# Attention block with feed-forward on eight cores: weight load ahead of the residual, flag sums on another engine, last tile in halves

**Trace summary.** How to read it: one execution, slowest core, us unless ns; L and a number is a source line. 1 busy time by engine, 2 the same in 40 slices (tenths; PEclk the granted TensorE clock), 3 DMA queues, 4 the chain that set the end, 5 groups by cost and what they waited for, 6 DMA issues and landing times.

```text
span 137.7 us, 3000 instructions; the slowest of 8 cores (130.3 to 137.7 us)
## 1 busy us (share of the span) xinstructions
PE 116.2 (84%) x822; PEld 76.1 (55%) x824; DVE 96.6 (70%) x196; ACT 66.3 (48%) x115; POOL 47.3 (34%) x57
## 2 busy tenths in 40 slices
PE   5898999399999996899901999999999999989720
PEld 5756686387767674645400334443677687654300
DVE  3645988962888609627009569898999988999940
ACT  0859588625332170366320418698526367557300
POOL 6309098716610000000000000001626998454940
PEclk9999998888999999999995599999999999999995
DMA  3999999500003440059960000000000000010482
GB/s 108 199 291 316 319 312 307 205 12 0 0 5 79 126 179 5 0 141 231 314 233 0 0 0 7 0 0 5 2 0 10 0 0 0 0 76 0 157 307 95
DMA packets 7865, 13.91 MB, mean 101 GB/s; under 512 B 794, under 2 KB 1818, under 8 KB 7844
## 3 DMA queue, kind: packets, MB, share of 16 engines
q1 hardware_dynamic: 7844, 13.66, 32.4%
HBM read 11.29 MB, written 2.11 MB: 97 GB/s over the span
## 4 chain that ended last, share of the span: by engine, by line
PE 66%; DMA 15%; issue 5%; DVE 4%; ACT 3%; SPq 2%; POOL 1%; DVEq 0%; ACTq 0%; POOLq 0%
DMA rhs_raw<-in_L_ffn_rhs 10%; PE bank L233 8%; PE bank L235 8%; PE bank L234 8%; PE bank L1278 5%; PE bank L1290 5%; DMA wq_raw<-in_L_cond_Wq 5%; PE bank L1320 5%; PE bank L1159 2%; PE bank L1160 2%; PE bank L1239 2%; PE bank L1185 2%; PE four_banks L1263 2%; PE four_banks L1185 2%; PE bank L1186 1%
## 5 line engine op out<-in xcount | busy, mean ns | idle before, releaser
L504 POOL TENSOR_TENSOR O_lo<-ou,O_hi 128x256 fp32r<-128x256 f32 x12 | 10.0, 858 | 57.8 <-ACT O_hi L583 57.8
L570 ACT ACTIVATE pr<-four_banks 128x1024 f32<-128x1024 f32 x16 | 15.8, 1022 | 14.3 <-PE four_banks L1269 14.3
L831 DVE TENSOR_REDUCE mx<-bank 128x4 f32<-128x512 f32 x16 | 10.5, 687 | 7.1 <-PE bank L1239 7.0
L1278 PE MATMUL bank<-pr,v 128*32 128x512 f32 x64 | 9.4, 659 | 6.3 <-DVE ou L837 6.3
L233 PE MATMUL bank<-wo_hi,O_hi 128*128 128x512 f32 x32 | 13.1, 410 | 0.2 <-issue 0.2
L235 PE MATMUL bank<-wo_hi,O_lo 128*128 128x512 f32 x32 | 12.7, 396 | 0.0
L234 PE MATMUL bank<-wo_lo,O_hi 128*128 128x512 f32 x32 | 12.7, 396 | 0.0
L822 DVE TENSOR_REDUCE mx<-four_banks 128x8 f32<-128x1024 f32 x8 | 9.5, 1221 | 4.0 <-PE four_banks L1231 3.9
L588 ACT ACTIVATE sq_junk<-bank 128x512 bf16<-128x512 f32 x8 | 4.8, 597 | 11.1 <-PE bank L235 11.1
L1290 PE MATMUL bank<-pr,sums_at 128*32 128x256 f32 x128 | 9.3, 413 | 0.0
L814 DVE TENSOR_TENSOR q_lo<-bank,q_hi 128x512 fp32r<-128x512 f32 x8 | 5.3, 681 | 5.4 <-ACT q_hi L553 5.4
(11 more groups left out here) (160 smaller groups left out, 287.8 us busy)
## 6 DMA issues: line engine op xcount, KB each, us to landing
x_raw<-in_xT SPq DMA_DIRECT2D x8, 256.0 KB, 7.7
xr<-in_x SPq DMA_DIRECT2D x2, 1024.0 KB, 9.6
out<-xr SPq DMA_DIRECT2D x8, 256.0 KB, 2.8
wq_raw<-in_L_cond_Wq SPq DMA_DIRECT2D x4, 256.0 KB, 6.8
wk_raw<-in_L_cond_Wk SPq DMA_DIRECT2D x4, 256.0 KB, 9.5
wv_raw<-in_L_cond_Wv SPq DMA_DIRECT2D x4, 256.0 KB, 9.0
wo_raw<-in_L_cond_Wo SPq DMA_DIRECT2D x1, 1024.0 KB, 12.2
gain_shift<-mod_rows SPq DMA_DIRECT2D x2, 512.0 KB, 4.7
```

The source lines that it names most:

```text
L504: ns.tensor_tensor(O_lo[:, g, tok], ou[b][:, g, tok], O_hi[:, g, tok].bitcast(F32), ALU.subtract).then_inc(o_lo.of(b, i, g), 1)
L570: nc.scalar.activation(pr[:, (n4(b, g) - 1) % 2, heads, :], four_banks[:, heads, :], ACT.Exp, scale=SCALE).then_inc(ex_done, 1)
L831: nc.vector.reduce_max(columns[:, :, c % 2], bank_of("MX", b, c, t)[:, :].rearrange("p (r k) -> p r k", k=P), AX.X).then_inc(mx_red[1], 1)
L1278: last = nc.tensor.matmul(psum[r * D:(r + 1) * D, :], v[:, b, h * D:(h + 1) * D], pr[:, (n4(b, g) - 1) % 2, r, :], start=True, stop=True)
```

**Timings so far.**

| | us |
|---|---|
| time, three runs | 138.9, 139.49, 142.53 (median 139.49) |
| profiled execution, span of the slowest core (4) | 137.7 |
| spans of cores 0 to 7 | 135.8, 130.3, 136.1, 133.2, 137.7, 133.5, 137.3, 131.3 |
| PE busy, core 4 | 116.2 (84%) |
| DVE busy | 96.6 (70%) |
| ACT busy | 66.3 (48%) |
| rhs_raw load, issue to landing | 13.6 |
| share of the chain of waits: PE, DMA | 66%, 15% |
| share of the chain: DMA of rhs_raw | 10% |

**Reference program.**

```python
# x (16, 512, 512) f32; 16 heads of 32; per core B=2, S=512, E=512
q, k, v = proj(Wq), proj(Wk), proj(Wv)
scores = jnp.einsum('bhsd,bhtd->bhst', q, k) * 32 ** -0.5
scores = jnp.where(mask[None, None, :, :], -jnp.inf, scores)
attn = softmax(scores, axis=-1)
out = einsum('bhst,bhtd->bhsd', attn, v) merged @ Wo.T
rms = jnp.sqrt(jnp.mean(out * out, axis=-1, keepdims=True) + EPS)
xn = out / rms * rms_scale
shift, sc = jnp.split(silu(cond) @ Wc.T + bc, 2, axis=-1)
xn = xn * (1.0 + sc[:, None, :]) + shift[:, None, :]
# feed-forward in int8: rows of xn and columns of rhs scaled by absmax / 127
q_lhs, q_rhs = clip(round(xn / lhs_scale)), clip(round(rhs / rhs_scale))
return x + (q_lhs @ q_rhs) * lhs_scale * rhs_scale
```

**Patch.**

1. `rhs_raw` moves in memory to where `wk_hi` was; its load waits for the keys of both batches and stands right behind the load of Wo, ahead of the key blocks, the gains and the residuals. The waits for room move with it: the first output copies of batch 0 wait as before, batch 1's no longer do, and the first spread of denominators (`rdb`, which takes the place of `rhs_raw`) waits for its rounding.
2. ScalarE starts with an exponential of one column of constants.
3. The mask is read so that each partition takes four rows that follow each other (one run of 2 KB in place of four of 512 B).
4. The sum of the first 384 columns of the mask's count is made by ScalarE, in one activation with an accumulated sum; two VectorE instructions of 384 columns go, and the flag itself is made behind the gather matrix.
5. The feed-forward, the rescaling, the residual sum and the store of the last tile are made in two halves of 256 columns, with banks 0 and 1 for the halves.

```diff
@@ -50,9 +50,9 @@
 }
 BANKS = (
     (("K", 0), ("MX", 0, 0), ("MX", 0, 1), ("MX", 0, 2), ("SC", 0, 0), ("MX", 0, 3), ("SC", 0, 1), ("SC", 0, 2),
-        ("SC", 0, 3), ("SC", 1, 0), ("SC", 1, 1), ("SC", 1, 2), ("SC", 1, 3),),
+        ("SC", 0, 3), ("SC", 1, 0), ("SC", 1, 1), ("SC", 1, 2), ("SC", 1, 3), ("FL", 0),),
     (("MX", 0, 0), ("MX", 0, 1), ("MX", 0, 2), ("SC", 0, 0), ("MX", 0, 3), ("V", 0), ("SC", 0, 1), ("SC", 0, 2),
-        ("SC", 0, 3), ("SC", 1, 0), ("SC", 1, 1), ("SC", 1, 2), ("SC", 1, 3),),
+        ("SC", 0, 3), ("SC", 1, 0), ("SC", 1, 1), ("SC", 1, 2), ("SC", 1, 3), ("FL", 1),),
     (("CNT",), ("MX", 0, 0), ("MX", 0, 1), ("MX", 0, 2), ("SC", 0, 0), ("MX", 0, 3), ("SC", 0, 1), ("SC", 0, 2),
         ("SC", 0, 3), ("SC", 1, 0), ("SC", 1, 1), ("SC", 1, 2), ("SC", 1, 3), ("QT", 1, 0),),
     (("CNB",), ("MX", 0, 0), ("MX", 0, 1), ("MX", 0, 2), ("SC", 0, 0), ("MX", 0, 3), ("SC", 0, 1), ("SC", 0, 2),
@@ -61,9 +61,10 @@
     (("Q", 0, 1), ("Q", 1, 0), ("Q", 1, 1), ("MX", 1, 0, 0), ("MX", 1, 0, 2), ("MT", 0, 1), ("MX", 1, 1, 1),
         ("MX", 1, 1, 3), ("MT", 1, 0), ("MX", 1, 2, 2), ("MX", 1, 3, 0), ("MX", 1, 3, 3), ("RT", 1), ("RT", 3),
         ("RSM",), ("WO", 0, 0), ("WO", 0, 3), ("WO", 1, 2), ("QT", 0, 2), ("QT", 1, 1), ("FF", 1, 1),),
-    (("Q", 0, 2), ("K", 1), ("KT", 1), ("Q", 1, 2), ("MX", 1, 0, 1), ("MX", 1, 0, 3), ("MX", 1, 1, 0), ("PV", 0, 0),
-        ("MX", 1, 1, 2), ("MX", 1, 2, 0), ("MX", 1, 2, 1), ("MX", 1, 2, 3), ("MX", 1, 3, 2), ("MT", 1, 1), ("RT", 0),
-        ("RT", 2), ("WO", 0, 2), ("WO", 1, 1), ("WO", 1, 3), ("FF", 0, 2), ("FF", 1, 0), ("QT", 1, 3), ("FF", 1, 3),),
+    (("Q", 0, 2), ("K", 1), ("KT", 1), ("Q", 1, 2), ("MX", 1, 0, 1), ("MX", 1, 0, 3), ("MX", 1, 1, 0),
+        ("PV", 0, 0), ("MX", 1, 1, 2), ("MX", 1, 2, 0), ("MX", 1, 2, 1), ("MX", 1, 2, 3), ("MX", 1, 3, 2),
+        ("MT", 1, 1), ("RT", 0), ("RT", 2), ("WO", 0, 2), ("WO", 1, 1), ("WO", 1, 3), ("FF", 0, 2), ("FF", 1, 0),
+        ("QT", 1, 3),),
     (("Q", 0, 3), ("KT", 0), ("V", 1), ("MM",), ("MT", 0, 0), ("Q", 1, 3), ("PV", 0, 1), ("PV", 0, 2),
         ("MX", 1, 3, 1), ("PV", 0, 3), ("PV", 1, 0), ("PV", 1, 1), ("PV", 1, 2), ("PV", 1, 3), ("WO", 0, 1),
         ("WO", 1, 0), ("QT", 0, 0), ("FF", 0, 0), ("QT", 0, 1), ("FF", 0, 1), ("QT", 1, 2), ("FF", 1, 2),),
@@ -151,7 +152,7 @@
         prod = sb("prod", [P, P], F32, fs)
         prod_flag = sb("prod_flag", [P, P], F32, fs)
         left_last = sb("left_last", [P, P], F32, fs)
-        left_first = sb("left_first", [P, S - P], F32, fs)
+        left_first = sb("left_first", [P, S - P], BF16, fs)
         sums = sb("sums", [P, 8], F32, fs)
         valid = sb("valid", [P, 1], F32, fs)
         sums_at = sb("sums_at", [P, D + ROWS - 1], F32, fs)
@@ -203,13 +204,13 @@
                 operand(n, early)
 
 
+        ou = [None, sb("ou1", [P, KC, S], F32, fs)]
+        ou[0] = sb("ou0", [P, KC, S], F32, fs)
+
+        O_hi = sb("O_hi", [P, KC, S], F32R, fs)
+        O_lo = sb("O_lo", [P, KC, S], F32R, fs)
         with ExitStack() as rounding:
             rhs_raw = sb("rhs_raw", [P, KC, E], F32, rounding)
-        ou = [None, sb("ou1", [P, KC, S], F32, fs)]
-        ou[0] = sb("ou0", [P, KC, S], F32, fs)
-
-        O_hi = sb("O_hi", [P, KC, S], F32R, fs)
-        O_lo = sb("O_lo", [P, KC, S], F32R, fs)
         rdb = sb("rdb", [P, KC, S], F32, fs)
         xm = sb("xm", [P, B * ST, E], F32, fs)
         q16 = sb("q16", [P, ST, E], I16, fs)
@@ -248,6 +249,7 @@
             ones_set, zeroed, ident_set = sem("ones_set"), sem("zeroed"), sem("ident_set")
             cnt_mm, valid_set, chain, selected = sem("cnt_mm"), sem("valid_set"), sem("chain"), sem("selected")
             gathered, fl, summed = sem("gathered"), sem("fl"), sem("summed")
+            first_left = sem("first_left")
             q_mm, q_hi_cp, q_lo_cp = sem("q_mm"), sem("q_hi_cp"), sem("q_lo_cp")
             k_mm, v_mm, v_cp = ([sem(f"{n}{b}") for b in range(B)] for n in ("k_mm", "v_mm", "v_cp"))
             kn_hi_cp, kn_lo_cp = sem("kn_hi_cp"), sem("kn_lo_cp")
@@ -292,7 +294,7 @@
                     "Q": [(q_lo_cp, n4(b, c))],
                     "K": [(kn_lo_cp, b + 1)],
                     "V": [(v_cp[b], 1)],
-                    "CNT": [(fl, 2), (gathered, 1)],
+                    "CNT": [(first_left, 1)],
                     "CNB": [(valid_set, 1)],
                     "KT": [(ks_lo_cp, b + 1)],
                     "MT": [(mrow_cp, 2 * b + c + 1)],
@@ -319,7 +321,7 @@
                     sp.dma_start(raws[n][:, k, :], src[k * P:(k + 1) * P, :]).then_inc(loaded[n][k], 16)
 
                 def load_mask():
-                    sp.dma_start(mask8[:, :, :], mask.rearrange("(c p) n -> p c n", p=P)).then_inc(mask_in, 16)
+                    sp.dma_start(mask8[:, :, :], mask.rearrange("(p c) n -> p c n", c=ST)).then_inc(mask_in, 16)
 
                 def load_small():
                     sp.dma_start(cond_s[:, :], condT).then_inc(small_in, 16)
@@ -334,16 +336,13 @@
                     sp.dma_start(wo_raw[:, :, :], woT.rearrange("(k p) e -> p k e", p=P)).then_inc(loaded["wo"][0], 16)
 
                 def load_rhs():
-                    sp.wait_ge(q_mm, KC)
                     sp.wait_ge(k_mm[0], 1)
-                    sp.wait_ge(v_mm[0], 1)
+                    sp.wait_ge(k_mm[1], 1)
                     sp.dma_start(rhs_raw[:, :, :], rhsT.rearrange("(k p) e -> p k e", p=P)).then_inc(rhs_in, 16)
 
                 def load_residual(b):
                     sp.wait_ge(q_mm, B * KC)
-                    sp.wait_ge(k_mm[0], 1)
                     sp.wait_ge(k_mm[1], 1)
-                    sp.wait_ge(v_mm[0], 1)
                     sp.wait_ge(v_mm[1], 1)
                     sp.dma_start(xr[b][:, :, :], x[b].rearrange("(t p) e -> p t e", p=P)).then_inc(xr_in[b], 16)
 
@@ -396,6 +395,7 @@
                 load("wv", 3)
                 load_small()
                 load_wo()
+                load_rhs()
                 key_block(1, 2)
                 key_block(1, 0)
                 key_block(1, 3)
@@ -405,7 +405,6 @@
                 load_gains(1)
                 load_residual(0)
                 load_residual(1)
-                load_rhs()
                 store(0, 0)
                 store(0, 1)
                 store(0, 2)
@@ -413,7 +412,7 @@
                 store(1, 0)
                 store(1, 1)
                 store(1, 2)
-                store(1, 3)
+                last_store(1, 3)
 
             def gpsimd(pool):
                 def constants():
@@ -506,14 +505,10 @@
 
             def room_for_outputs(eng, b, g, copies):
 
-                if (b, g) == next(item for item in copies if item[0] == b):
-                    if b:
-                        for c in range(KC):
-                            r_round.made(eng, c)
-                    else:
-                        eng.wait_ge(q_mm, KC)
-                        eng.wait_ge(k_mm[0], 1)
-                        eng.wait_ge(v_mm[0], 1)
+                if (b, g) == copies[0]:
+                    eng.wait_ge(q_mm, KC)
+                    eng.wait_ge(k_mm[0], 1)
+                    eng.wait_ge(v_mm[0], 1)
 
             def residual_sum(eng, ns, b, t):
                 eng.wait_ge(rescaled, n4(b, t))
@@ -528,6 +523,16 @@
                         nc.scalar.activation(by_head(his[n][:, k, :]), rows_of_heads(raws[n][:, k, :]), ACT.Copy).then_inc(hi[n], 1)
                     else:
                         nc.scalar.activation(his[n][:, k, :], raws[n][:, k, :], ACT.Copy).then_inc(hi[n], 1)
+
+                def first_activation():
+                    act.wait_ge(ones_set, 2)
+                    nc.scalar.activation(sq_junk[:, 0:1], minus_half[:, :], ACT.Exp)
+
+                def keys_left():
+                    act.wait_ge(gathered, 1)
+                    act.wait_ge(fl, 1)
+                    nc.scalar.activation(left_first[:, :], bank_of("CNT")[:, 0:S - P], ACT.Copy, bias=float(S),
+                                         scale=-float(S), accum_out=sums[:, 3:4]).then_inc(first_left, 1)
 
                 def keys_high(b):
                     act.wait_ge(k_mm[b], 1)
@@ -618,6 +623,7 @@
                     act.wait_ge(rs_mm, 1)
                     nc.scalar.activation(rhs_scale[:, :], bank_of("RSM")[:, :], ACT.Copy).then_inc(rs_cp, 1)
 
+                first_activation()
                 split_hi("x0", 0)
                 split_hi("wq", 0)
                 split_hi("x0", 1)
@@ -633,6 +639,7 @@
                 split_hi("x1", 0)
                 split_hi("x1", 1)
                 split_hi("x1", 2)
+                keys_left()
                 query_high(0, 0)
                 split_hi("x1", 3)
                 query_high(0, 1)
@@ -765,16 +772,15 @@
                     dve.wait_ge(valid_set, 1)
                     nc.vector.tensor_scalar(gather[:, :], prod[:, :], valid[:, :], None, ALU.mult).then_inc(gathered, 1)
 
+                def flag_products():
+                    dve.wait_ge(chain, 1)
```

(40 more changed lines are left out.)

**Forecast.** The prediction took the kernel to be bound, where the change acts most, by the feed-forward weights' load; 6.1 + 0.4 + 0.5 = 7.0 us from 139.5 gave about 132.5, set to 132.0 us for early loads, between 129.3 and 134.8.

**Effect.** Run time went down by 6.4%.

The changed kernel takes 0.936 of the time of the kernel before (95% interval 0.930 to 0.942). Its two shortest runs took 130.25 and 130.87 us, those of the kernel before 138.9 and 139.49 us. The medians, 136.42 and 140.25 us, lie closer because that of the changed kernel counts two runs in which four and two cores ran at a granted clock of about 0.81; the ratio leaves such runs out.

The account below looks back on a forecast made before the run.

Parts of the forecast that it names:

- The load of the feed-forward weights: Middle: issued some 30 us ahead of use, it lands in time; TensorE's 6.3 us wait goes.
- the slow clock: TensorE behind the wait: 4.86 us of work at half clock takes about half, a further 2.3 us gained.
- The loss that was feared: Rival: slow clock falls elsewhere, key blocks queue behind the 1 MB load; 4 us given back, about 137 us; no separate chance.
- Sized by core: Middle: core 4 gains 8.6 us; core 6, waiting only 3.8 us, becomes the slowest and gains about 6.1 us.
- the flag sums that leave VectorE: Start: two instructions of about 0.55 us leave VectorE ahead of a query copy TensorE waits for; perhaps 0.5 us.
- the mask's longer runs: Start: the mask's load in longer runs, given no gain.
- the early activation: Start: moves a table load off the first split; given nothing, as the chain runs over a later weight load.
- the last tile in halves: End: first rescaling hides behind the second half's matmuls, about 0.4 us gained, while a second store adds an issue.
- The sum: Slowest core: 6.1 + 0.4 + 0.5 = 7.0 us from 139.5, about 132.5; 132.0 said.
- the laggard of the early loads: Core 6's extra length comes partly from disturbed early loads that may not recur; 132.0 said in place of 132.5 us.

**Why the prediction was right on the whole, and wrong at both ends.**

**The load of the feed-forward weights: right, and the main cause.** The prediction said that VectorE's wait for these weights, which held TensorE for up to 6.3 us, and the slow clock behind it would go. With this load moved alone the kernel took 0.9535 of the time before (95% interval 0.919 to 0.988), about 6.5 us less; with the whole change it took 0.936, about 9.0 us less. The stage between the first weighing of values and the first output projection fell from between 33.2 and 38.0 us, by core, to 29.7 to 29.8 us on every core, with the load moved alone and with the whole change alike. The loss that was feared didn't come. The key blocks behind this load gave nothing back: with the load moved alone neither this stage nor the one before it (29.0 us) became longer. And the slow clock didn't fall elsewhere: the mean granted clock rose from between 0.937 and 0.977, by core, to between 0.969 and 0.986.

**Sized by core: right.** The prediction split the term in the wait and the clock: 6.3 + 2.3 us on core 4, 3.8 + 2.3 us on core 6. By the stage's length the two cores gained 8.3 and 5.8 us, so 2.0 us on each are left for the slow clock, in place of 2.3. Over all eight cores the stage fell by 1.2 to 2.7 us more than the wait. In the changed kernel the granted clock is 1.00 over 73.4 to 80 us of core 4, where it was 0.52, that is, near the lower of its two levels (1.2 GHz), after a stretch with 2.84 us of matmuls in 7.40. "TensorE: Matmul & The Clock Gate" of the Trainium skill (Part 1) says that the array falls back to 1.2 GHz when it idles; the trace agrees, 0.52 behind the gap and 1.00 without it.

**Why the load was late: the queue, not the issue.** The weights took 13.6 us to land on core 4 because both residual loads, 2 MB, stood ahead of them. With nothing changed but the order of the three loads they were issued at 56.7 us (58.5 before) and landed 7.5 us later, TensorE didn't wait for them on any core, and the kernel took 0.944 of the time before (0.931 to 0.958). The new place in memory and the issue 29 us earlier weren't needed for the gain; they buy slack.

**The start: the term was too small, and given to the wrong part.** The prediction gave 0.5 us to the flag sums that leave VectorE and nothing to the mask's longer runs. TensorE reached the first key rows 2.2 us sooner (29.0 to 26.75 us, median of the cores), and with the flag sums put back on VectorE it still reached them at 26.9 us, so these are worth 0.2 us at most, less than the kernels with the same start differ among themselves (26.7 to 27.15 us in the five with the mask's new layout, 28.5 to 29.2 in the three without). What moved is the loads behind the mask: the mask landed 8.0 us after its issue in place of 9.6, and the first split of the key weights, next in the queue, started at 13.74 in place of 15.37 us, while the last landing ahead of the mask stayed (12.0 and 11.9 us). That explains 1.6 of the 2.2 us. The step that failed was to cost the mask by its own use, which nothing waits long for, and not by what queues behind it at a time when the DMA engines' busy share is 0.96 (core 4 before, 4 to 12 us). That the early activation is worth nothing was right as far as the traces tell: the first split starts 1.4 us sooner and the last of `wq` not at all. The mask's layout wasn't run alone, so its share is read from the traces and not measured by itself. "Perfetto Trace Analysis" of the Trainium skill (DMA Optimizations) says that transfers under 2 KB carry a significant overhead each; the mask's landing, 1.6 us sooner with runs of 2 KB in place of 512 B, agrees.

**The next stage: its 0.5 us are not the change's.** From the first key rows to the first weighing of values the median fell from 29.6 to 29.05 us, and on core 4 from 30.0 to 29.1. On core 4 before, TensorE had 2.81 us of matmuls in the 5 us from 21 us, and its granted clock was 0.81 there and in the 8 us behind; in the changed kernel it had 4.58 us and 1.00 (length, busy PE, PEld, DVE, ACT, POOL, then PEclk, DMA share, GB/s; before, then changed):

```profile
21.00:26.00 5.00, 2.81 (x11) 1.96 (x9) 4.63 (x9) 4.54 (x9) 3.59 (x4) 0.81 0.90 298
26.00:34.00 8.00, 7.74 (x36) 6.38 (x40) 4.54 (x10) 2.50 (x6) 4.17 (x4) 0.81 0.07 28
```

```profile
21.00:26.00 5.00, 4.58 (x20) 3.49 (x19) 5.00 (x8) 3.69 (x8) 3.42 (x3) 1.00 0.94 294
26.00:34.00 8.00, 8.00 (x66) 6.29 (x64) 5.66 (x8) 4.46 (x8) 6.48 (x6) 1.00 0.36 126
```

But that doesn't make the stage longer by itself. On core 0 of the changed kernel TensorE had 2.45 us of matmuls in the same 5 us and a clock of 0.81 in the 8 us behind, and the stage took 29.0 us:

```profile
26.00:34.00 8.00, 8.00 (x47) 6.39 (x46) 4.71 (x8) 3.86 (x9) 5.51 (x5) 0.81 0.10 36
```

In the kernel before, cores 0 to 3 took 29.0 to 29.2 us and cores 4 to 7 30.0 to 30.5. With only the order of the three loads changed, which the program comes to at 54 us or later, the start was as long as before (29.2 us) and this stage took 29.0 to 29.2 us on all cores. So the 0.5 us come from how that one execution ran on cores 4 to 7; why is open.

**The end: wrong in sign.** The prediction gave the last tile in halves a gain of 0.4 us. The stage from the last output-projection matmul to the end became 1.4 us longer (16.55 to 17.95 us, median). The arithmetic did as forecast, or nearly: the last addition ended 1.5 us after the last matmul against 1.8 us with only the tile whole again and 2.2 us before. But TensorE's last semaphore instruction, after all output was stored and every other engine was through, came 1.5 to 2.5 us late on every core. With the tile whole again the stage took 16.85 us; with halves and one store it took 18.3 us, so the second store isn't the cause. With the halves kept and six matmuls taken out of the warm-up, at the other end of the program, TensorE's last instruction came with the others on all cores, and the stage took 16.35 us (six cores; two had a slower clock), 0.5 us less than with the tile whole. By these medians, whose ranges over the cores overlap, the gain of the halves is of about the size forecast, and the late instruction hid it. So the cause is where TensorE's last instructions come to lie in its program, not what the halves do. The step that failed is that the prediction counted the end by VectorE and the stores alone and put nothing for TensorE's last instruction. The halves made its program longer by 4 matmuls and their weight loads; with 12 instructions fewer, and also with one more (the flag sums put back add one wait), the last came on time. The likeliest mechanism is the fetch of a block of instructions that holds the last one. In the changed kernel a fetch of 16 KB starts at 126.6 us on the slowest core, 0.7 us after TensorE's DRAIN, takes 1.2 us, and the last instruction follows at 129.2; on all 16 cores of the two kernels with a late end it follows the end of this fetch by 1.2 to 1.6 us. The kernels that end on time have the same fetch, but their last instruction doesn't wait for it: with six warm-up matmuls fewer it came, on core 6, as the fetch began. "Advanced Engine Details and Errata" of the Trainium skill (ISA Cache) says that instructions are held in lines of 16 KB, 256 instructions each; a boundary of such a line that falls between the drain and the last instruction would do what is seen. The runs show that the position decides, and the traces that the late instruction follows the fetch; that a line's boundary lies there is argued and not shown.

**The sum: in the range, in part by luck.** By the spans of core 4, which fell from 137.7 to 125.9 us, the start gave 3.5 us, the next stage 0.9, the weights' load and the clock 8.3, the projection 0.1, and the end took back 1.0. The time, 0.936 of the one before, or 9.0 us, is that of the slowest core, and forecast were 7.5. The middle came as forecast, the start 1.7 us better in the median and the end 1.8 us worse, so these two misses cancel. The forecast took core 6 for the slowest of the changed kernel; it ended at 126.5 us, and the slowest was core 0 with 129.3, whose first key rows came last, at 29.2 us. Before, the latest core reached them at 31.9 us. That the laggard of the early loads was less late is the rest; the prediction had allowed 0.5 us for it. By the prediction's own numbers the slowest core would have gained 6.5 us and not 6.1 in the middle, as core 6 was 0.4 us shorter than core 4 from the outset.

**What to carry to other kernels.**

When one load is waited for, look first at what stands ahead of it in its queue: here a swap with two large loads that nobody needs yet was worth as much as a new place in memory. A small load costs what queues behind it while the DMA engines are full, so cost its layout by that. Before you judge a gain at the very end, such as work cut in halves, look at the last instruction of every engine, and try a few instructions more or fewer on the one that is late.

**What the runs showed of the hardware that was not expected.**

- The end of a program can wait for one engine's last instruction by 1.5 to 2.5 us, on every core alike, and the wait goes when its program is 12 instructions shorter or one longer. The late instruction came 1.2 to 1.6 us after the end of a fetch of 16 KB of instructions.
- Behind TensorE's idle gap the stage lost 1.2 to 2.7 us more than the gap, with no relation to its length: 1.2 us behind 2.3 us, 2.7 and 1.4 behind two gaps of 3.3, 1.2 behind 5.9, 2.0 behind 6.3.
- The mask's 256 KB in 512 runs of 512 B took 1.6 us longer to land than in 128 runs of 2 KB, read in kernels that differ in more than this.
- The issue of a store took 0.33 us on some cores and up to 2.4 us on others at the end of the same kernel. In the run with the flag sums put back, three cores whose TensorE ended on time still had a last stage of 18.1 to 18.4 us, and the issue of their last half store took 0.9 to 1.3 us; the five others had 15.8 to 16.6 us and 0.4 to 0.7. Why is open.
